# A decoder layer on one core: scores of a unit ahead of the product with V of the unit in front

**Trace summary.** How to read it: one execution, slowest core, us unless ns; L and a number is a source line. 1 busy time by engine, 2 the same in 40 slices (tenths; PEclk the granted TensorE clock), 3 DMA queues, 4 the chain that set the end, 5 groups by cost and what they waited for, 6 DMA issues and landing times.

```text
span 585.6 us, 9035 instructions
## 1 busy us (share of the span) xinstructions
PE 564.5 (96%) x2978; PEld 459.6 (78%) x2978; DVE 437.9 (75%) x765; ACT 260.7 (45%) x545; POOL 254.5 (43%) x206
## 2 busy tenths in 40 slices
PE   5989999999989999999999999999999999999995
PEld 5977889888768787878778787877878787787784
DVE  5788694858987777776877777687777767678965
ACT  4453152443584264344626434372644437253503
POOL 0254332224266248417534841753385175335023
PEclk9999999999999999999999999999999999999999
DMA  8940404060223200230211023021202202000003
GB/s 297 339 110 18 127 2 143 0 162 23 86 73 109 77 32 36 72 107 0 107 45 62 36 72 107 0 107 36 72 36 72 107 0 107 19 17 0 1 2 143
DMA packets 28939, 43.38 MB, mean 74 GB/s; under 512 B 5813, under 2 KB 14261, under 8 KB 28921
## 3 DMA queue, kind: packets, MB, share of 16 engines
q1 hardware_dynamic: 28920, 43.15, 21.9%
HBM read 33.18 MB, written 6.29 MB: 67 GB/s over the span
## 4 chain that ended last, share of the span: by engine, by line
PE 82%; DVE 9%; issue 3%; POOL 2%; ACT 2%; DMA 0%; DVEq 0%; SPq 0%; POOLq 0%; ACTq 0%
PE bank L458 23%; PE bank L459 23%; PE bank L460 23%; PE bank L655 5%; PE bank L672 4%; PE bank L464 2%; PE bank L741 1%; DVE rope_tmp L1054 1%; DVE raw L1089 1%; POOL rope_tmp L1589 1%; DVE xacc L1054 1%; POOL rstd L1534 1%; DVE mid_lo L1054 1%; DVE wide_lo L1054 1%; PE bank L494 1%
## 5 line engine op out<-in xcount | busy, mean ns | idle before, releaser
L796 ACT ACTIVATE rope_tmp<-bank 64x512 f32<-64x512 f32 x160 | 95.0, 594 | 123.2 <-PE bank L460 93.0
L1589 POOL TENSOR_TENSOR rope_tmp<-rope_tmp,sinT 128x512 f32<-128x512 f32 x64 | 82.2, 1294 | 111.1 <-ACT rope_tmp L796 111.1
L458 PE MATMUL bank<-wide_hi,mid_hi 128*128 128x512 f32 x320 | 125.2, 391 | 2.0 <-DVE rope_tmp L1054 1.7
L460 PE MATMUL bank<-wide_hi,mid_lo 128*128 128x512 f32 x320 | 124.6, 389 | 0.0
L459 PE MATMUL bank<-wide_lo,mid_hi 128*128 128x512 f32 x320 | 124.5, 389 | 0.0
L458 PE MATMUL bank<-xnT_hi,wide_hi 128*128 128x512 f32 x256 | 102.0, 398 | 0.0
L459 PE MATMUL bank<-xnT_lo,wide_hi 128*128 128x512 f32 x256 | 100.2, 391 | 0.0
L460 PE MATMUL bank<-xnT_hi,wide_lo 128*128 128x512 f32 x256 | 100.0, 391 | 0.0
L1529 POOL TENSOR_TENSOR wide_lo<-raw,wide_hi 128x512 fp32r<-128x512 f32 x64 | 87.8, 1402 | 26.1 <-ACT wide_hi L796 26.1
L1054 DVE TENSOR_TENSOR rope_tmp<-bank,cosT 128x512 f32<-128x512 f32 x80 | 55.0, 688 | 51.1 <-ACT rope_tmp L796 50.0
L796 ACT ACTIVATE mid_hi<-bank 128x512 fp32r<-128x512 f32 x64 | 33.0, 601 | 105.2 <-PE bank L672 105.2
(11 more groups left out here) (123 smaller groups left out, 828.6 us busy)
## 6 DMA issues: line engine op xcount, KB each, us to landing
raw<-in_L_xattn_Wq SPq DMA_DIRECT2D x8, 1024.0 KB, 6.6
raw<-in_L_xattn_Wo SPq DMA_DIRECT2D x16, 512.0 KB, 3.7
v_now<-v_scratch SPq DMA_DIRECT2D x8, 512.0 KB, 3.3
v_scratch<-turned SPq DMA_DIRECT2D x14, 256.0 KB, 2.4
k_rot<-k_rot SPq DMA_DIRECT2D x7, 512.0 KB, 2.9
raw<-in_ctx SPq DMA_DIRECT2D x8, 256.0 KB, 4.0
q_mem<-in_L_xattn_Wv SPq DMA_DIRECT2D x4, 512.0 KB, 4.7
q_mem<-in_L_xattn_Wk SPq DMA_DIRECT2D x4, 512.0 KB, 6.3
```

Source lines behind the costliest of these rows:

```text
L458: pe.matmul(dst, lhs[0], rhs[0], start=first, stop=False)
L460: return pe.matmul(dst, lhs[1], rhs[0], start=False, stop=last)
L796: return act.activation(dst, src, ACT.Copy)
L1589: pool.tensor_tensor(swapped[:, b, :], swapped[:, b, :], sinT[:, t * UTOK:(t + 1) * UTOK], ALU.mult).then_inc(rope_sin, 1)
```

**Starting point.**

| what | value |
|---|---|
| time, median of 3 runs | 590.95 us (588.64 to 591.3) |
| profiled execution: its own time, its span | 587.39 us, 585.6 us |
| granted TensorE clock, mean of the span | 0.996 |
| TensorE busy | 564.5 us, 96% of the span |
| VectorE busy | 437.9 us, 75% |
| ScalarE busy | 260.7 us, 45% |
| GpSimd busy | 254.5 us, 43% |
| chain of waits, share of TensorE | 82% |
| all waits of TensorE for a named releaser | 16.4 us, the longest 4.0 us (for the first load) |

**Task.**

```python
x = x + _L0_attn_ref(_layernorm(x), mask, weight, bias)
x = x + _L0_xattn_ref(_layernorm(x), ctx, ctx, pos, mask, Wq, Wk, Wv, Wo)
x = x + _L0_ffn_ref(_layernorm(x), A, B, Wr)

# in _L0_xattn_ref, once Wq, Wk, Wv have been applied
q = q * cos + _rotate_half(q) * sin
k = k * cos + _rotate_half(k) * sin
scores = jnp.einsum('bhqd,bhkd->bhqk', q, k) / jnp.sqrt(jnp.float32(D))
attn = jax.nn.softmax(jnp.where(mask == 0, -1e9, scores), axis=-1)
x = jnp.einsum('bhqk,bhkd->bhqd', attn, v)
return x.transpose(0, 2, 1, 3).reshape(nb, q_len, H * D) @ Wo
```

**Patch.** In every unit TensorE now runs `scores(u)`, then `times_v(u-1)`, then the projections; before it ran `scores(u)`, the projections, `times_v(u)`. In the first unit the query projections `second_q(1)` to `second_q(3)` run ahead of `late_v(2)` and `late_v(3)`, and the late V results go to the TR banks in place of the WO banks. `times_v(0)` runs inside unit 1, behind `scores(1)`. Units 1 and 2 are written out, so that the TensorE loop has one pass fewer. The orders of ScalarE, VectorE and GpSimd are changed to match: the last two `q_add` of a unit stand ahead of `turn_probs`, and the third `q_sin` ahead of `normalise`.

```diff
             def late_v(v):
-                pe.wait_ge(qk_dve, QK_Q + v + 1)
+                pe.wait_ge(shift_done, v - 1)
...
-                        m = mm3(WO[v % 2][:, j * PW:(j + 1) * PW], (ctxT_hi[:, c, tok], ctxT_lo[:, c, tok]),
+                        m = mm3(TR[v % 2][:, j * PW:(j + 1) * PW], (ctxT_hi[:, c, tok], ctxT_lo[:, c, tok]),
...
-            def times_v(g, u, t):
+            def times_v(g, u, t, tiles_out=True):
                 pe.wait_ge(d_v, 16 * g + 16)
-                if not isinstance(u, int) or u > 0:
+                if tiles_out:
                     pe.wait_ge(x_added, ADDED_1 + UTILES * (u - 1) + 2)
-                else:
-                    pe.wait_ge(v_copied, 4 * PAIRS)
                 for r in range(2):
                     pe.wait_ge(pT_ready, 2 * u + r + 1)
+                    if r:
+                        pe.wait_ge(v_copied, 4 * PAIRS)
...
-            def unit(g, u, t, g_out, new_wq=None):
+            def unit(u, t, g_out, new_wq=None, first=False):
                 scores(u, t)
+                times_v(g_out, u - 1, 1 - t, tiles_out=not first)
                 for h in range(GROUP):
                     next_q(u, t, h, new_wq)
                 for i in range(UTILES):
                     output_tile(g_out, u - 1, 1 - t, i)
-                times_v(g, u, t)
...
             scores(0, 0)
-            second_q(1)
-            second_q(2)
+            for h in range(1, GROUP):
+                second_q(h)
             late_v(2)
             late_v(3)
-            second_q(3)
-            times_v(0, 0, 0)
-            with pe.Fori(0, KV_HEADS - 1) as g:
-                unit(g, 2 * g + 1, 1, g, new_wq=CH * (g + 1))
+            unit(1, 1, 0, new_wq=CH, first=True)
+            pe.wait_ge(d_k, 16)
+            unit(2, 0, 0)
+            with pe.Fori(1, KV_HEADS - 1) as g:
+                unit(2 * g + 1, 1, g, new_wq=CH * (g + 1))
                 pe.wait_ge(d_k, 16 * (g + 1))
-                unit(g + 1, 2 * g + 2, 0, g)
+                unit(2 * g + 2, 0, g)
...
+            times_v(KV_HEADS - 1, LAST - 1, 0)
             scores(LAST, 1)
...
# ScalarE, first unit
             move_max(0, 0)
+            swap_q(1, 1, 1)
             move_max(0, 1)
-            exponentials(0)
+            exponentials(0, 0)
+            swap_q(1, 1, 2)
+            exponentials(0, 1)
             move_sum(0, 0)
+            swap_q(1, 1, 3)
             move_sum(0, 1)
-            swap_q(1, 1, 1)
-            swap_q(1, 1, 2)
             late_copy_v(2)
             late_copy_v(3)
-            swap_q(1, 1, 3)
...
# VectorE, every later unit
                 q_add(u + 1, 1)
+                q_add(u + 1, 2)
                 q_cos(u + 1, 1 - t, 3)
                 add_output(u - 1, 1 - t, 0, ring(t, 0))
+                q_add(u + 1, 3)
+                add_output(u - 1, 1 - t, 1, ring(t, 1))
                 turn_probs(u, 0)
                 turn_probs(u, 1)
-                q_add(u + 1, 2)
-                add_output(u - 1, 1 - t, 1, ring(t, 1))
-                q_add(u + 1, 3)
...
# GpSimd, every later unit
                 q_sin(u + 1, 1 - t, 1)
+                q_sin(u + 1, 1 - t, 2)
                 normalise(u, 0)
                 normalise(u, 1)
-                q_sin(u + 1, 1 - t, 2)
```

More of the change, by code:

```diff
@@ L881, in late_copy_v @@
                 copy(late_v_stage(v).rearrange("p (g t d) -> p t g d", t=2, g=2),
-                     WO[v % 2][:, :].rearrange("p (t g d) -> p t g d", t=2, g=2)).then_inc(v_copied, 1)
+                     TR[v % 2][:, :].rearrange("p (t g d) -> p t g d", t=2, g=2)).then_inc(v_copied, 1)
             def round_wv(p):
@@ L951, in move_sum, with exponentials @@
                 shift_halves(other_sum, half_sum, j).then_inc(sum_moved, 2 if j is None else 1)
-            def exponentials(u):
-                for j in range(2):
+            def exponentials(u, *halves):
+                for j in halves or range(2):
                     act.wait_ge(shift_done, 2 * u + j + 1)
@@ L1340, in first_unit @@
                     find_max(0, j)
+                q_cos(1, 1, 0)
                 join_max(0, 0)
                 shift(0, 0)
-                q_cos(1, 1, 0)
+                q_add(1, 0)
                 join_max(0, 1)
                 shift(0, 1)
+                q_cos(1, 1, 1)
+                q_add(1, 1)
                 find_sum(0, 0)
+                q_cos(1, 1, 2)
                 find_sum(0, 1)
-                q_add(1, 0)
+                q_add(1, 2)
                 join_sum(0, 0)
+                q_cos(1, 1, 3)
+                q_add(1, 3)
                 join_sum(0, 1)
-                q_cos(1, 1, 1)
                 turn_probs(0, 0)
                 turn_probs(0, 1)
[L1354 to L1358, removed]
             def unit(u, t):
@@ L1598, in first_unit @@
             def first_unit():
-                q_sin(1, 1, 0)
+                for h in range(GROUP):
+                    q_sin(1, 1, h)
                 normalise(0, 0)
                 normalise(0, 1)
-                for h in range(1, GROUP):
-                    q_sin(1, 1, h)
             def unit(u, t):
```

**Forecast.** TensorE was taken to bound the second stage, so only its idle time and slower clock could be won: 2.5 + 1.6 = 4.1 us, less 0.7 us of wait, net 3.4 us, giving 587.5 us, range 585.0 to 590.2.

**Effect.** Run time stayed within half a per cent, down by 0.29%.

| what | before | after |
|---|---|---|
| median of 20 runs | 588.89 us (586.13 to 591.3) | 587.38 us (585.13 to 588.64) |
| ratio to before, 95% interval | | 0.9971 (0.9957 to 0.9985) |
| profiled execution, span | 585.6 us | 585.8 us |
| first scores (L655) start, in those spans | 152.72 us | 155.45 us |
| from there to the end of the span | 432.9 us | 430.35 us |

The change makes the kernel faster by 0.3%, about 1.7 us by the ratio. The two profiled spans do not show that: the execution after lost 2.7 us before its first scores and won 2.55 us behind them. So the spans have to be cut there.

The account below looks back on a forecast made before the run.

Parts of the forecast that it names:

- a gain of 3.4 us: Whole kernel, net: 4.1 us returned at the hole at the start, less 0.7 us of wait at the first projections.
- Its likeliest outcome, faster by over 0.5%: Whole kernel: faster by over 0.5% had chance 0.57; within 0.5% had 0.37, slower by over 0.5% had 0.06.
- TensorE has some 5.6 us of other work while the last query is rotated, which covers the chain: First unit: projections ahead of late V work cover swap, sine, add; the 2.48 us wait before unit 1's scores returns.
- The term of 1.6 us for the slower clock: Behind the first hole, 170 to 180 us: clock 0.83, about 1.7 us lost; 1.6 us counted as returned.
- The wait for the split weights, 0.7 us: First projections with new weights: TensorE comes earlier, GpSimd splits at 1.3 us each against 0.7 us chunks; 0.7 us lost.
- Nothing in the later units: Later units: no gain expected, as TensorE has no hole between output tiles, product with V and scores.
- The turned probabilities were forecast for 223.5 us: Later units: moved behind the last rotated query, they end near 223.5 us, needed only behind the scores near 226.5.
- The gain was put down to the early projections alone: First unit: projections ahead of the late V work return 2.5 + 1.6 = 4.1 us.

**Why the prediction was right in its time and too high in its gain.**

The main cause of the gain is one hole in TensorE's work at the start of the attention, ahead of the scores of the second unit: it shrank from 2.48 to 0.98 us, and a new wait for split weights behind it took back about 0.5 us. The low clock that sometimes follows the hole showed in neither trace of the changed kernel, but that it became rarer is not shown: the mean granted clock was 0.995 in 31 and 0.994 in 11 executions of the kernel before, 0.995 in 20 and in 10 of the changed one (means over whole spans). The forecast named this hole, and its 587.5 us met the measured 587.38. But it forecast a gain of 3.4 us, and 1.7 us were measured (ratio 0.9971, 0.9957 to 0.9985). Measured once more, the changed kernel took 587.08 us beside 588.28 (ratio 0.9994, 0.9968 to 1.002), which is not clear of noise. That the time was met was luck: the 590.95 us from which the forecast counted were the median of three runs, and twenty runs of the kernel before gave 588.89. Its likeliest outcome, faster by over 0.5%, did not come; the gain was 0.3%.

- **"TensorE has some 5.6 us of other work while the last query is rotated, which covers the chain": failed.** The work in between was there, but the rotation ended 0.98 us too late. It had been costed as swap, sine and add alone. In the new order of ScalarE the half swap stood behind a move of softmax sums, for which ScalarE idled 1.89 us, so it began 2.6 us after its input was ready. With that swap alone put ahead of the sums, the wait fell to 0.57 us; there a cosine product on VectorE, behind a join of sums, held it.
- **The term of 1.6 us for the slower clock: mis-sized.** It was read as 1.7 us and added as 1.6, and it was counted in full from one trace. A second trace of the kernel before shows the same 2.48 us hole with the clock at 1.00 in place of 0.83, and 431.25 us from the first scores to the end in place of 432.9. The changed kernel needs 430.35 us for this stretch. That the two traces may come from different chips is not ruled out. So the change is worth 0.9 us against an execution without the low clock and 2.55 us against one with it. The measured 1.7 us lies between; how often the low clock comes was not counted. For the start of a kernel the Trainium skill says the like (TensorE: Matmul & The Clock Gate, section "What's actually happening": the number of slow products there is "run-variable" for the same kernel). The two traces show such a difference behind a hole in the middle of a kernel (0.83 and 1.00).
- **The wait for the split weights, 0.7 us: a little high.** Its idle time is 0.21 us, but the products around it start about 0.5 us later than without it (0.95 us apart in place of 0.46). So 2.48 - 0.98 - 0.5 gives 1.0 us for the idle time alone, beside the 0.9 us of the stretch. The wait did not grow when TensorE came 0.4 us sooner to these weights (0.21 us of idle time again, with the half swap of the last query put ahead of the sums on ScalarE).
- **Nothing in the later units: right, with a miss inside.** Twelve units take 309.52 us before and after. The turned probabilities were forecast for 223.5 us, 3 us ahead of their use. They ended at 225.08 and the last rotated query at 223.27, where the forecast had it move forward from 222.3; the scores started at 224.63 and the product with V at 226.51. The slack was about 1.4 us for each.
- **The gain was put down to the early projections alone: incomplete.** With only the first unit reordered, TensorE waits 1.91 us for the turned probabilities in place of the query, and the kernel shows no gain (588.39 us beside 588.28 before, ratio 0.997 to 1.0016). In its trace, the slowest of ten executions, the clock fell to 0.66 over 5 us, and it took 432.95 us from the first scores on; without the 2.0 us of longer products it would be about 431.0 (an estimate), still nearer to the 431.25 us of the kernel before than to the 430.35 of the changed one. With only the swap, the hole grows to 4.50 us and the kernel is slower by 0.5% (1.0026 to 1.007). Of the three only both together measured a gain: projections first makes the query early, and the scores then cover the wait for the probabilities. The intervals of the early projections alone and of both together overlap, so the times by themselves do not settle how much the swap adds.

From the kernel after, VectorE's timeline of a steady unit, behind the numbers above:

```profile
221.57 1.70 DVE L1057 TENSOR_TENSOR q_mem<-rope_tmp 128x512 f32<-128x512 f32 x1 [1.08 <-POOL rope_tmp L1592]
...
223.79 1.29 DVE L1314 STREAM_TRANSPOSE pT<-turned 128x512 f32<-128x512 f32 x2
```

**What to carry to other kernels.**

When work is moved so that a chain on other engines can finish behind it, walk that chain in the new instruction order of each engine: a piece that stands behind an unrelated wait starts late, however early its input is. A hole that is closed for one input can open for the next, as it did here for the turned probabilities and the split weights; ask what the first instruction behind it waits for second. A slow clock seen behind a hole in one trace can be a cost of some executions only, as it was here; weigh it by more than one trace, and cut the spans at a common instruction before they are compared.

**What the hardware showed that was not expected.**

- The same idle time of 2.48 us, in the same kernel, was followed by a granted clock of 0.83 over 10 us in one execution and 1.00 in another. A shorter one of 1.91 us, in the kernel with only its first unit reordered, was followed by 0.66 over 5 us, which is 0.83 over the same 10 us. In the two traces of the changed kernel 0.98 us was followed by 1.00.
- The first stage does the same too: of eight traces, two had a clock of 1.00 at 10 to 20 us and started the first scores at 152.7 and 153.2 us; the others had 0.83 there and started them at 154.8 to 156.5 us. Both kinds occur with the first stage's code unchanged. Between the two traces of the kernel before this start moved by 3.4 us, more than the whole change brings.
